# Loads split by consumer, layer normalisation by halves, and a new order of steps, in a two-row RWKV-6 and feed-forward kernel

## The diff under test

- x is loaded in halves with a semaphore each. The second half of row 0 is issued by ScalarE, and so are the two loads of w1, behind the row-0 copies.
- Of `wx2` only the row slices that `mus` and `mus_pair` read are loaded (five loads in place of one).
- The r and k weights, the bonus and the row selector come before w2, with a semaphore of their own, `proj_loaded`. The wait for `const_loaded` is taken out of `r_out`, `bonus_in` and `r_proj`.
- Statistics, power, normalisation and transposes go by halves of a row, and the transposes wait for each token block.
- Six small matmuls (`fill`) stand between the row-0 transposes and `rank`.
- The lists of steps of all four engines get a new order, in both rows.

The diff, cut; the order of the later steps is left out:

```diff
-        first_loads = [(ident_s, ident), (mu0_s, mu0), (wx0_s, wx0)]
-        rank_loads = [(wx2_s, wx2)]
+        first_loads = [(ident_s, ident), (wx0_s, wx0), (mu0_s, mu0)]
+        rank_loads = [(wx2_s[rows, k, :], wx2[rows, k, :]) for rows, k in
+                      ((slice(0, 2 * R), MW), (slice(0, R), MR), (slice(R, 2 * R), MK),
+                       (slice(2 * R, 3 * R), MV), (slice(3 * R, 4 * R), MG))]
         mix_loads = [(xb_s, x_bias), (ww1_s, ww1), (ww2_f, ww2), (bw2_s, b_w2), (b1_s, b1)]
-        loads = [(wp_f[:, :, WR], wr), (wp_f[:, :, WK], wk), (wp_f[:, :, WV], wv), (wp_f[:, :, WG], wg),
-                 (u_s, bonus), (masks_f, level_masks), (ident_q, ident_pair), (ones_s, head_ones), (planes_s[:, 1:2], low_rows),
-                 (b2_s, b2), (gnw_s, gn_w), (gnb_s, gn_b), (wo_s, wo)]
+        proj_loads = [(wp_f[:, :, WR], wr), (wp_f[:, :, WK], wk), (u_s, bonus), (planes_s[:, 1:2], low_rows)]
+        loads = [(wp_f[:, :, WV], wv), (wp_f[:, :, WG], wg), (masks_f, level_masks), (ident_q, ident_pair),
+                 (ones_s, head_ones), (b2_s, b2), (gnw_s, gn_w), (gnb_s, gn_b), (wo_s, wo)]
...
+        def load_half(eng, p, h):
+            half = slice(h * HC, (h + 1) * HC)
+            eng.dma_start(xt[:, p, half, :], x_tok[p, :, half, :]).then_inc(x_loaded[p][h], 16)
+
         block = ctx.enter_context(nc.Block())
...
             for dst, src in first_loads:
                 sp.dma_start(dst[:], src).then_inc(first_loaded, 16)
-            do(load_x, ROW1)
+            do(load_x, ROW1, 0)
+            do(load_x, ROW1, 1)
             for dst, src in rank_loads:
-                sp.dma_start(dst[:], src).then_inc(rank_loaded, 16)
+                sp.dma_start(dst, src).then_inc(rank_loaded, 16)
             for dst, src in mix_loads:
                 sp.dma_start(dst[:], src).then_inc(mix_loaded, 16)
-            sp.dma_start(w1_cols_s[:, :], w1_cols).then_inc(w1_cols_loaded, 16)
-            sp.dma_start(w1_rows_s, w1_rows).then_inc(w1_rows_loaded, 16)
+            for dst, src in proj_loads:
+                sp.dma_start(dst[:], src).then_inc(proj_loaded, 16)
             sp.dma_start(w2_cols_s, w2_cols).then_inc(w2_cols_loaded, 16)
             for dst, src in loads:
                 sp.dma_start(dst[:], src).then_inc(const_loaded, 16)
...
+            def load_x(n, p, h):
+                load_half(act, p, h)
+
+
+            def load_w1(n, p):
+                act.dma_start(w1_cols_s[:, :], w1_cols).then_inc(w1_cols_loaded, 16)
+                act.dma_start(w1_rows_s, w1_rows).then_inc(w1_rows_loaded, 16)
...
                 act.activation(xh[:, p, :, 1:T + 1], x_halves[p], ACT.Copy).then_inc(xh_ready, 1)
 
 
             def x_out(n, p):
-                act.wait_ge(xnT_psum, n)
+                act.wait_ge(xnT_psum, 2 * n)
                 for a in range(HB):
                     act.activation(xnT[:, p, a, 1:T + 1], x_halves[p][:, a, :], ACT.Copy).then_inc(xnT_ready, 1)
 
...
                 once(act, planes_ready, n)
-                once(act, const_loaded, n, 16 * len(loads))
                 act.wait_ge(r_psum, n)
...
+            do(load_x, ROW0, 1)
             do(x_out, ROW0)
             do(x_high, ROW0)
-            do(x_out, ROW1)
-            do(sign_in, ROW0)
+            do(load_w1, ROW0)
             do(xp_tanh, ROW0, 0)
             do(xp_tanh, ROW0, 1)
+            do(sign_out, ROW0)
+            do(abs_out, ROW0)
+            do(w_tanh, ROW0)
+            do(sign_in, ROW0)
+            do(decay, ROW0)
+            do(x_high, ROW1)
+            do(x_out, ROW1)
             do(gelu, ROW0, 0)
-            do(w_tanh, ROW0)
-            do(sign_out, ROW0)
+            do(r_out, ROW0)
             do(gelu, ROW0, 1)
-            do(abs_out, ROW0)
-            do(x_high, ROW1)
-            do(decay, ROW0)
-            do(r_out, ROW0)
+            do(k_out, ROW0)
             do(gelu, ROW0, 2)
-            do(k_out, ROW0)
             do(xp_tanh, ROW1, 0)
             do(xp_tanh, ROW1, 1)
...
-                pool.wait_ge(const_loaded, 16 * len(loads))
+                pool.wait_ge(proj_loaded, 16 * len(proj_loads))
...
-            def ln_power(n, p):
+            def ln_power(n, p, h):
                 once(pool, zeros_ready, n)
-                pool.wait_ge(ln_var, n)
-                pool.tensor_tensor(rstd[:, p, :], var_eps[:, p, :], minus_half[:, 0:C], ALU.pow)\
+                pool.wait_ge(ln_var, 2 * p + h + 1)
+                half = slice(h * HC, (h + 1) * HC)
+                pool.tensor_tensor(rstd[:, p, half], var_eps[:, p, half], minus_half[:, 0:HC], ALU.pow)\
                     .then_inc(ln_rstd, 1)
...
-            do(ln_power, ROW0)
-            do(ln_power, ROW1)
+            do(ln_power, ROW0, 0)
+            do(ln_power, ROW0, 1)
+            do(ln_power, ROW1, 0)
+            do(ln_power, ROW1, 1)
+            do(planes, ROW0)
+            do(w2_halve, ROW0)
+            do(mix_sum, ROW0, 1)
+            do(mix_sum, ROW0, 2)
             do(h_low, ROW0, 0)
             do(h_low, ROW0, 1)
-            do(mix_sum, ROW0, 1)
-            do(mix_sum, ROW0, 2)
-            do(planes, ROW0)
-            do(w2_halve, ROW0)
             do(mix_sum, ROW0, 3)
             do(h_low, ROW0, 2)
             do(mix_sum, ROW0, 4)
             do(diagonal_in, ROW0)
             do(k_step, ROW0, 0)
...
-            def ln_stats_step(n, p):
-                dve.wait_ge(x_loaded[p], 16)
-                for c in range(C):
...
+            def ln_stats_step(n, p, h):
+                dve.wait_ge(x_loaded[p][h], 16)
+                half = range(h * HC, (h + 1) * HC)
+                for c in half:
                     last = dve.bn_stats(stats[:, p, c, :], xt[:, p, c, :])
                 last.then_inc(ln_stats, 1)
-                dve.wait_ge(ln_stats, n)
-                for c in range(C):
+                dve.wait_ge(ln_stats, 2 * p + h + 1)
+                for c in half:
                     last = dve.bn_aggr(meanvar[:, p, c, :], stats[:, p, c, :])
                 last.then_inc(ln_aggr, 1)
-                dve.wait_ge(ln_aggr, n)
-                dve.tensor_scalar(var_eps[:, p, :], meanvar[:, p, :, 1], LN_EPS, None, ALU.add)\
-                    .then_inc(ln_var, 1)
...
-            def ln_apply(n, p):
-                dve.wait_ge(ln_rstd, n)
-                wait(dve, xnT_psum, p)
-                for c in range(C):
-                    last = dve.tensor_scalar(xn[:, c, :], xt[:, p, c, :], meanvar[:, p, c, 0:1],
-                                             rstd[:, p, c:c + 1], ALU.subtract, ALU.mult)
-                last.then_inc(xn_ready, 1)
+                dve.wait_ge(ln_aggr, 2 * p + h + 1)
+                dve.tensor_scalar(var_eps[:, p, h * HC:(h + 1) * HC], meanvar[:, p, h * HC:(h + 1) * HC, 1],
+                                  LN_EPS, None, ALU.add).then_inc(ln_var, 1)
+
+
+
+            def ln_apply(n, p, h):
+                dve.wait_ge(ln_rstd, 2 * p + h + 1)
+                wait(dve, xnT_psum, 2 * (p - 1) + h + 1)
+                for c in range(h * HC, (h + 1) * HC):
+                    dve.tensor_scalar(xn[:, c, :], xt[:, p, c, :], meanvar[:, p, c, 0:1],
+                                      rstd[:, p, c:c + 1], ALU.subtract, ALU.mult).then_inc(xn_ready, 1)
...
             def bonus_in(n, p):
-                once(dve, const_loaded, n, 16 * len(loads))
                 dve.wait_ge(r_ready, n)
...
-            do(ln_stats_step, ROW0)
-            do(ln_apply, ROW0)
-            do(ln_stats_step, ROW1)
-            do(ln_apply, ROW1)
+            do(ln_stats_step, ROW0, 0)
+            do(ln_stats_step, ROW0, 1)
+            do(ln_apply, ROW0, 0)
+            do(ln_apply, ROW0, 1)
+            do(ln_stats_step, ROW1, 0)
             do(shift, ROW0, 0)
             do(mix0, ROW0, 0)
             do(shift, ROW0, 1)
+            do(mix0, ROW0, 1)
+            do(ln_apply, ROW1, 0)
+            do(ln_stats_step, ROW1, 1)
+            do(ln_apply, ROW1, 1)
+            do(place_ww2, ROW0)
+            do(mix, ROW0)
             do(x_low, ROW0)
-            do(mix0, ROW0, 1)
+            do(mix_pair, ROW0, 1, 0)
+            do(mix_pair, ROW0, 1, 1)
+            do(alpha_in, ROW0)
+            do(mix_pair, ROW0, 3, 0)
             do(shift, ROW1, 0)
-            do(alpha_in, ROW0)
+            do(mix_pair, ROW0, 3, 1)
+            do(masks_in, ROW0)
+            do(alpha_out, ROW0)
             do(shift, ROW1, 1)
-            do(mix, ROW0)
-            do(place_ww2, ROW0)
             do(mix0, ROW1, 0)
             do(mix0, ROW1, 1)
-            do(mix_pair, ROW0, 1, 0)
-            do(masks_in, ROW0)
-            do(mix_pair, ROW0, 1, 1)
-            do(mix_pair, ROW0, 3, 0)
-            do(mix_pair, ROW0, 3, 1)
             do(centre_wv, ROW0)
+            do(decays, ROW0, range(1, 4))
+            do(decays, ROW0, range(4, 7))
             do(bonus_in, ROW0)
-            do(alpha_out, ROW0)
             do(diagonal_out, ROW0)
+            do(mix, ROW1)
```

(223 more changed lines are left out.)

5 lines of the change are left out of this document (4 added, 1 removed).

## The program it belongs to

```python
xn = _layernorm(x, axis=-1)
# attention branch, on xn
delta = shifted - xn                                  # shifted: the token before
xp = tanh((xn + delta * mu0) @ W_x0.T).reshape(..., 5, R)        # R = 32
mus = einsum('blnr,hnr->blnh', xp, W_x2) + x_bias     # mu_r, mu_w, mu_k, mu_v, mu_g
r, k = (xn + delta * mu_r) @ W_r.T, (xn + delta * mu_k) @ W_k.T
w = -exp(tanh((xn + delta * mu_w) @ W_w1.T) @ W_w2.T + b_w2)
v, g = (xn + delta * mu_v) @ W_v.T, (xn + delta * mu_g) @ W_g.T
o_t = r_t . (S + u * k_t v_t);   S = exp(w_t) * S + k_t v_t      # 4 heads, along the tokens
s = (groupnorm(o) * gn_weight + gn_bias) * silu(g) @ W_o.T
# feed-forward branch, on xn; bw = mean(|w|, axis=1) * sign(w)
z = gelu(xn @ bw1.T + b1) @ bw2.T + b2                # 1024 hidden
out = x + s * silu(z)
```

## Baseline

| | before |
|---|---|
| time, median of 3 | 134.92 us (134.83 to 137.28) |
| profiled execution: its time | 133.63 us |
| profiled execution: span of the slowest core | 131.7 us (all cores 130.2 to 131.7) |
| busy, of that span: TensorE matmuls | 117.7 us (89%) |
| VectorE, ScalarE, GpSimd | 84.4, 62.8, 70.2 us |
| HBM read, written | 6.70 MB, 1.05 MB |
| one mixing step on VectorE (L706, 128x512) | 745 ns, x20 |

### Profiler output for the unedited kernel

One profiled execution on the slowest core, in us unless ns is written; L12 is line 12 of the kernel. 1 busy time (PEld: TensorE's weight loads), 2 busy tenths in 40 slices (PEclk: granted clock), 3 DMA queues, 4 the chain that ended last, 5 costly groups with the idle time before them and its releaser, 6 DMA issues.

```text
span 131.7 us, 3023 instructions; the slowest of 8 cores (130.2 to 131.7 us)
## 1 busy us (share of the span) xinstructions
PE 117.7 (89%) x1237; PEld 74.5 (57%) x1237; DVE 84.4 (64%) x154; ACT 62.8 (48%) x85; POOL 70.2 (53%) x61
## 2 busy tenths in 40 slices
PE   4991299999999999999999999899978899999970
PEld 2440263456543875556657668397555567786550
DVE  0545699497580308879794581634867699668972
ACT  3006064889949431463158569812355642612600
POOL 3030300009999964392649999898455553359100
PEclk9999657999999999999999999999999999999998
DMA  3599999800000000000000000000000000100024
GB/s 113 152 258 321 373 325 258 235 0 7 0 0 0 0 0 5 0 0 5 0 0 7 0 0 7 0 0 5 0 5 0 0 7 0 63 22 0 0 89 150
DMA packets 6269, 7.93 MB, mean 60 GB/s; under 512 B 1776, under 2 KB 5488, under 8 KB 5872
## 3 DMA queue, kind: packets, MB, share of 16 engines
q1 hardware_dynamic: 6256, 7.75, 18.8%
HBM read 6.70 MB, written 1.05 MB: 59 GB/s over the span
## 4 chain that ended last, share of the span: by engine, by line
PE 74%; DVE 8%; DMA 6%; ACT 4%; issue 3%; SPq 1%; POOL 1%; DVEq 0%
PE front_ps L1015 21%; PE proj_ps L1015 19%; PE back_ps L1015 12%; PE hid_ps L1015 10%; PE ffn_ps L1015 9%; DMA xt<-in_x 6%; DVE RK L808 3%; PE back_ps L1026 1%; DVE PT L795 1%; DVE stats L662 1%; ACT hf L353 1%; SPq L314 1%; ACT RK L392 1%; DVE xn L678 1%; PE back_ps L1208 1%
## 5 line engine op out<-in xcount | busy, mean ns | idle before, releaser
L556 POOL TENSOR_TENSOR hl<-hf,hh 128x512 f16<-128x512 f32 x16 | 18.5, 1157 | 22.8 <-ACT sign L455 15.2
L353 ACT ACTIVATE hh<-hid_ps,b_s,alpha 128x512 f16<-128x512 f32 x16 | 12.5, 781 | 20.4 <-PE hid_ps L1015 19.3
L706 DVE SCALAR_TENSOR_TENSOR yy<-front_ps,xb_s,delta 128x512 f32<-128x512 f32 x20 | 14.1, 745 | 7.6 <-issue 5.3
L291 POOL TENSOR_TENSOR yy<-yy,xnT 128x1024 f32<-128x1024 f32 x8 | 17.7, 2230 | 0.0
L547 POOL TENSOR_TENSOR RK<-RK,D 128x256 f32<-128x256 f32 x10 | 8.6, 855 | 14.1 <-PE back_ps L1015 14.1
L1015 PE MATMUL proj_ps<-yy,wp_f 128*128 128x512 f32 x32 | 15.1, 596 | 0.0
L1015 PE MATMUL ffn_ps<-sign,hh 128*128 128x256 f16 x64 | 14.9, 274 | 0.0
L1015 PE MATMUL ffn_ps<-sign,hl 128*128 128x256 f16 x64 | 14.8, 273 | 0.0
L795 DVE COPY_PREDICATED PT<-masks_s,back_ps 128x512 f32<-128x512 uint8 x12 | 10.9, 908 | 3.9 <-PE back_ps L1015 3.9
L1015 PE MATMUL hid_ps<-xh,sign 128*128 128x512 f16 x32 | 12.2, 383 | 0.4 <-ACT hf L353 0.4
L353 ACT ACTIVATE hf<-hid_ps,b_s,alpha 128x512 f32<-128x512 f32 x16 | 12.4, 776 | 0.0
(11 more groups left out here) (109 smaller groups left out, 207.1 us busy)
## 6 DMA issues: line engine op xcount, KB each, us to landing
xt<-in_x SPq DMA_DIRECT2D x2, 512.0 KB, 6.1
w_cols_s<-in_w_cols SPq DMA_DIRECT2D x1, 1024.0 KB, 8.4
vf<-in_w_rows SPq DMA_DIRECT2D x1, 1024.0 KB, 11.0
gate<-in_w_cols SPq DMA_DIRECT2D x1, 1024.0 KB, 13.7
out_y<-xt SPq DMA_DIRECT2D x4, 256.0 KB, 2.2
wx_s<-in_wx SPq DMA_DIRECT2D x1, 640.0 KB, 9.6
wx_s<-in_wx SPq DMA_DIRECT2D x1, 256.0 KB, 6.1
wp_f<-in_wv SPq DMA_DIRECT2D x1, 256.0 KB, 11.9
```

Of the source, the lines that this page charges most:

```text
L291: eng.tensor_tensor(y, y, xnT[:, p, :, 1:T + 1], ALU.add).then_inc(y_ready[o], 1)
L353: last = act.activation(dst[:, m % 2, :], hid_ps[:, :], ACT.Gelu, bias=b1_s[:, m:m + 1], scale=alpha1[:, m:m + 1])
L556: pool.tensor_tensor(hl[:, m % 2, :], hf[:, m % 2, :], hh[:, m % 2, :], ALU.subtract)\
L706: dve.scalar_tensor_tensor(yy[:, o, a * T:(a + 1) * T], front_ps[:, b * T:(b + 1) * T], xb_s[:, a, k:k + 1], delta[:, p, a, :], ALU.add, A ...
```

## Timing with the edit

The kernel now needs 17.9% more time.

The changed kernel takes 158.20 us (median of 6, 157.79 to 159.58) where the kernel of before takes 136.83 in the same comparison (134.83 to 150.8): slower, ratio 1.179 with a 95% interval of 1.168 to 1.190. The profiled execution took 157.79 us, span 155.9. The ratio leaves out the executions of the kernel of before in which a few cores ran at a low clock, while every execution of the changed kernel has such cores.

What follows compares the result with a forecast made beforehand. TensorE was taken to bound the kernel: 134.9 us, less 8.1 at the front, plus 4.9 given back, less 0.5 in later stalls, makes 131.2 us, 8 times in 10 between 128.3 and 134.8.

Steps and rivals of the forecast that it cites:

- TensorE bounds the kernel.: TensorE is busy in nearly every microsecond from 16 to 120 us; its order matters only where it idles or is low-clocked.
- 8.1 us can be had at the front: Front of kernel: about 5.4 us idle before the row-1 transposes, 1.9 half clock in rank, 0.9 in the transposes.
- 2.5 us of copy, shift and first mix: Behind the row-0 transposes: 2.5 us given back, as no row-1 work covers copy, shift and first mix any more.
- 0.8 for the tanh before mus: At the tanh before mus: 0.8 us given back, no longer covered by row-1 work.
- 0.6 in the two mixes: In the two mixes before the decay rank: 0.6 us given back, no longer covered by row-1 work.
- 1 us at the decay tanh, behind the sign and absolute passes over w2.: Decay tanh on ScalarE, now behind the two passes over w2: 1 us given back.
- The strongest way to the other side: Late w1 and w2 loads hold ScalarE; TensorE idles some 6 us more, half clock returns, 138 us; slower over 2%: 0.11.
- 0.5 us saved in the later stalls.: TensorE's idle time from 70 to 100 us (1.27) and 100 to 120 us (1.37): 0.5 us saved.

## Afterwards

### Why the prediction was wrong

It forecast 131.2 us (faster); measured were 158.2 us (ratio 1.179, 1.168 to 1.190). The main cause is a drop of TensorE's granted clock to 0.81, on 16 of 24 pairs of cores in six executions; in the traced one it begins at 16.5 to 17.0 us and lasts, but for a stretch at half clock, to the end. It is worth some 16 us: with the sign and absolute passes over w2 moved behind the decay, cores at 0.81 end at 147.5 to 150.6 us and cores of the same kernel, on the same chip, without the drop at 131.8 to 133.4; with the normalised x set to zero that kernel takes 136.3 us in place of 152.4 (on another chip). A second cause is worth 5.8 us, the wait of ScalarE for w2 (158.2 to 152.4 us when its passes stand behind the decay). What is left, 136.3 against 133.7 for the kernel of before, was not taken apart by a run; on zeros and without the wait for w2 at the tanh, the new order was still not faster. The trace on zeros shows the late w2 in another place: TensorE waits 3.50 us for the halved w2, and the clock behind it is 0.70 in the mean from 34 to 44 us, by estimate 3 us of full-clock work. The two are more than the 5 us that rank starts earlier.

- **"TensorE bounds the kernel."** Right, and more than was meant: since it is busy nearly all the time, its clock is in the time. With w2's passes late, a core at 0.81 of the clock takes some 12% longer than one without the drop.
- **"8.1 us can be had at the front" (5.4 idle, 1.9 and 0.9 of half clock).** In part: rank began at 12.5 us in place of 17.45 and took 3.7 in place of 5.3 to 5.5. The row-1 transposes still took 1.97 us, at the half clock, now behind the wait for the tanh. And the worth of the front was over-counted. With zero matmuls in the idle stretch of the kernel of before and rank at the full clock, so that only the half clock was gone, the median span in the traced execution fell from 131.0 to 130.25 us. Idle time at the front is a gain only if all that follows can come forward with it, and here w2 could not.
- **"2.5 us of copy, shift and first mix", "0.8 for the tanh before mus", "0.6 in the two mixes".** The first two held, the third was not needed: on core 2 rank starts 2.4 us behind the row-0 transposes, TensorE waits 0.78 us for the tanh, and it does not wait for the two mixes.
- **"1 us at the decay tanh, behind the sign and absolute passes over w2."** This is the step of the sum that failed. The wait was 9.59 us on core 2 and 7.61 on core 1, with a half clock behind it until about 38 us. The passes were priced by their own length, and the sum had no term for the landing of w2's load, though the page of before had it at 13.7 us from issue. The new order of loads shifted it from 22.9 to 27.3 us, and the steps that need it were moved forward.
- **"The strongest way to the other side": the loads of w1 and w2 hold ScalarE, TensorE idles 6 us more, and the time is 138 us.** For w2 it came true: cores without the drop to 0.81 ended at 136.0 to 141.0 us. The loads of w1, its other half, held nobody: ScalarE's pass over w1 began without a wait. At an 11% chance for slower it was held too unlikely; nothing in the sum had checked it.
- **The clock was reckoned with two levels only.** The forecast counted the end of the half clock at rank as pure gain. That the third level could come was in no term and in no rival, and it is the larger part of the miss. Where it was seen: with the full clock at rank 12 us after the start, on real data, on 16 of 24 pairs of the changed kernel and on 14 of 16 with w2's passes late. Without the zero matmuls ahead, with rank begun at the half clock, it was on none of 16 pairs on the same chip as those 14, and on another chip on none of 16 with w2's passes late as well. On that other chip it was also on none of 16 with the warm-up but rank behind a 4 us wait (half clock again), and on none of 20 with zeros in place of x. In the kernel of before it was on 4 of 56, 3 of them on the first of the two chips. That taking the zeros away takes the level away is shown; that the data and the wait do so too is less sure, as no kernel with the early full clock on real data was run on the chip where they were tried. The Trainium skill, in TensorE: Matmul & The Clock Gate, section Seeing it yourself, describes a peak-current limiter that takes TensorE to 13/16 of its clock once a third core of a die runs dense matmuls and that zero operands do not trip. The trace agrees on the level (0.81), and the runs agree on the data as far as they go. They differ on the extent: the page has the whole die, here cores 2 and 3 were low while 0 and 1 of the same die stayed at 1.00, and in the kernel of before, where TensorE is busy 89% of the slowest core's span, 52 of 56 pairs did not have it.
- **What stays open.** A full clock at rank goes with the level in most pairs, but it is neither enough nor always there: the kernel of before showed the level on 4 pairs, though rank was at the half clock in its trace, and the same kernel with its gap filled had rank at the full clock on all cores of the execution that was traced, none of them at 0.81. In its four executions one pair of 16 was at 0.837, and one more pair and a single core at 0.91 to 0.92. There rank started 3 us later, 15.6 to 18.7 us over the cores in place of 11.5 to 13.2 in the two kernels that had the level on most pairs, and on seven of eight cores in two pieces. Whether the spread over the cores, the gap or the work of the other engines makes the difference was not tried.
- **"0.5 us saved in the later stalls."** This came out where the clock was full: with both causes removed (w2's passes late, no zero matmuls) TensorE idled 1.07 and 1.05 us from 70 to 100 and from 100 to 120 us, in place of 1.27 and 1.37. It did not make that kernel faster: at 0.967 to 0.987 it took 137.5 us, 3.1% above before. Its TensorE waits 3.5 us for the halved w2, which the kernel of before did not; there the sum over w2 came 7 to 8 us later (at 43.7 us), when the halved w2 was there.

### What to carry to other kernels

Before a step is moved forward on an in-order engine, look up when the load behind it, and behind everything ahead of it in that engine's list, lands. And where eight cores run TensorE without pause, look at the granted clock of every core and every execution first: a warm-up that has the cores enter their first dense real work at the full clock can cost far more than the half clock that it avoids. Here taking the zero matmuls out brought 152.4 us to 137.5, at a price of some 3 us in rank.

### What the runs showed of the hardware

- A third clock level, 0.81, on pairs of cores (0 and 1, 2 and 3, and so on), beginning within the same half microsecond on both pairs that had it in the traced execution of the changed kernel, and lasting to the end of the kernel, though TensorE was idle for 9.6 us and at 0.50 in between: it came back to 0.81, not to 1.00.
- It was on 14 of 16 pairs on real data and on 0 of 20 on zeros, in the same order of steps, but on two chips.
- The granted clock in the records reads 1.00 until its first change. In the changed kernel without the warm-up it reads 1.00 from 8 to 18 us while the eight transposes take 2.09 us and the rank matmuls 6.45, against 1.04 and 3.70 behind a warm-up. At the start of a kernel the durations tell the clock, not the column.
